# A state-space phase in which the product with C is made on transposed states in four of sixteen turns

### Which function is being tuned?

```python
ts, Bm, Cm = split(conv @ xproj_w)        # 64, 16, 16 columns
delta = softplus(ts @ dt_w + dt_b)
A = -exp(A_log)
def step(state, inp):
    h_t, d_t, g_t, B_t, C_t = inp
    dA = exp(A[None, :, :] * d_t[:, :, None])
    new = dA * state + d_t[:, :, None] * B_t[:, None, :] * h_t[:, :, None]
    y = einsum('bin,bn->bi', new, C_t) + D * h_t
    return new, y * g_t
_, ys = scan(step, zeros, (conv, delta, silu(gate), Bm, Cm))
out = ys @ out_w + out_b
```

### What does the change do?

In turns 1, 4, 7 and 13 of every half, VectorE makes only the two scans. TensorE transposes the states in two rounds of four 128x128 pieces into the bank TBANK (one of the three banks of the exp, whose ring now has two), ScalarE copies each round to SBUF in two passes with the column of C as its per-partition scale, and TensorE adds the pieces into YBANK by eight 128x128 products with the identity as the moving operand, which turns them back. C is transposed once a half ("ct", turn 9) for these scales. These turns need no broadcast of C. A scan that reuses the states' slots waits for the second round of transposes. Three preparation pieces ("bc"/"xn0" on ScalarE, "pow1" on GpSimd) move to other turns.

```diff
-        YBANK, CBANK, DABANK, PROD = banks[0:2], banks[2], banks[3:6], banks[6:8]
+        YBANK, CBANK, DABANK, TBANK, PROD = banks[0:2], banks[2], banks[3:5], banks[5], banks[6:8]
...
+        TURNED, CT_AT = (1, 4, 7, 13), 9
...
-            "tensor": [("h", -1), ("c0", 1), ("c1", 2), ("g", 3), ("ts", 6), ("bc", 7), ("dt", 8), ("result", 10), ("norm", 13)],
-            "scalar": [("h", 0), ("c0", 2), ("c1", 3), ("g", 5), ("silu", 6), ("ts", 7), ("xn0", 7), ("bc", 8), ("dt", 9),
+            "tensor": [("h", -1), ("c0", 1), ("c1", 2), ("g", 3), ("ts", 6), ("bc", 7), ("dt", 8), ("ct", CT_AT), ("result", 10), ("norm", 13)],
+            "scalar": [("h", 0), ("c0", 2), ("c1", 3), ("g", 5), ("silu", 6), ("ts", 7), ("bc", 8), ("xn0", 8), ("ct", CT_AT), ("dt", 9),
                        ("exp", 10), ("ln", 11), ("mid", 11), ("xn1", 12), ("norm", 14)],
             "vector": [("stats0", 2), ("stats1", 6), ("w", 11), ("result", 13)],
-            "gpsimd": [("y0", 1), ("y1", 2), ("pow0", 3), ("bias", 5), ("pow1", 7), ("rest", 9),
+            "gpsimd": [("y0", 1), ("y1", 2), ("pow0", 3), ("bias", 5), ("rest", 9), ("pow1", 10),
                        ("low", 12), ("sum", 12), ("delta", 13), ("du", 14)]}
         SSM_FIRST = {
-            "tensor": ("norm", "h", "c0", "c1", "g", "ts", "bc", "dt"),
...
-                    V.tensor_tensor_scan(D["st"][:, u % RING, :], DABANK[u % 3][:, :], D["dbu"][:, u % DBU_RING, :],
+                    if n - RING // 2 in TURNED:
+                        e.wait_ge(s_turn, turn_round(c, n - RING // 2, 1) + 1)
+                    elif c and n < RING // 2 and SSM_N + n - RING // 2 in TURNED:
+                        e.wait_ge(s_turn, turn_round(c - 1, SSM_N + n - RING // 2, 1) + 1)
+                    V.tensor_tensor_scan(D["st"][:, u % RING, :], DABANK[u % 2][:, :], D["dbu"][:, u % DBU_RING, :],
                                          D["last"][:, 2 * n + blk:2 * n + blk + 1] if c % 2 else 0.0,
                                          ALU.mult, ALU.add).then_inc(s_scan, 1)
                 if n == 0 and c:
                     finish(c - 1)
+                if n in TURNED:
+                    return
                 u = c * UNITS + 2 * n
                 e.wait_ge(s_scan, u + 2)
-                e.wait_ge(s_bc, c * SSM_N + n + 1)
+                e.wait_ge(s_bc, direct(c, n) + 1)
...
+                elif what == "ct":
+                    e.wait_ge(s_turn, ct_round(c) + 1)
+                    S.activation(D["CT"][:, c % 2, :, :], TBANK[:, 0:SUP * 32].rearrange("p (t n) -> p t n", n=32)[:, :, SSM_N:],
+                                 ACT.Copy).then_inc(s_turned, 1)
...
-                    if u >= 3:
-                        e.wait_ge(s_scan, u - 2)
-                    S.activation(DABANK[u % 3][:, :], D["delta"][:, c % 2, blk, :], ACT.Exp,
+                    if u >= 2:
+                        e.wait_ge(s_scan, u - 1)
+                    S.activation(DABANK[u % 2][:, :], D["delta"][:, c % 2, blk, :], ACT.Exp,
                                  scale=D["negA"][:, blk, n:n + 1]).then_inc(s_da, 1)
+                    if blk == 0 and n - 2 in TURNED:
+                        scaled(c, n - 2, 1)
+
+            def scaled(c, n, r):
+
+                u = c * UNITS + 2 * n + r
+                e.wait_ge(s_turn, turn_round(c, n, r) + 1)
+                if u >= RING:
+                    e.wait_ge(s_acc, u + 1 - RING)
+                for t in range(2):
+                    last = S.activation(D["sc"][:, u % RING, t * 2 * P:(t + 1) * 2 * P], TBANK[:, t * 2 * P:(t + 1) * 2 * P], ACT.Copy,
+                                        scale=D["CT"][:, c % 2, 2 * r + t, n:n + 1])
+                last.then_inc(s_turned, 1)
 
             def back(c, n):
+                if n in TURNED:
+                    scaled(c, n, 0)
                 if c % 2 == 0:
                     for blk in range(2):
                         u = c * UNITS + 2 * n + blk
@@ -1850,6 +1893,13 @@
                                                D["yb"][:, blk, :].rearrange("p (j s) -> p s j", s=SPB)[:, s, :],
                                                ssm_out_w[:, blk, :], start=(blk == 0), stop=(blk == 1))
                         ins.then_inc(s_out, 1)
+                    return
+                if what == "ct":
+                    e.wait_ge(s_evac, product(c, "bc") + 1)
+                    e.wait_ge(s_turned, ct_round(c))
+                    for t in range(SUP):
+                        last = T.transpose(TBANK[:, 32 * t:32 * (t + 1)], D["v0"][0:32, t * P:(t + 1) * P], ident[0:32, 0:32])
+                    last.then_inc(s_turn, 1)
                     return
                 xT = D["xT"][:, c % 2 * W:(c % 2 + 1) * W]
                 if what == "h" and c % 2 == 0:
@@ -1884,17 +1934,38 @@
                     last.then_inc(s_prod, 1)
 
             def front(c, n):
+                if n in TURNED:
+                    return
                 if n == 0:
                     e.wait_ge(s_low, c + 1)
-                e.wait_ge(s_mult, c * UNITS + 2 * n)
+                e.wait_ge(s_mult, 2 * direct(c, n))
                 T.matmul(CBANK[:, :], ssm_sel[:, n, :], D["bc"][:, c % 2, :], start=True, stop=True).then_inc(s_bc, 1)
 
             def back(c, n):
+                if n in TURNED:
+                    u = c * UNITS + 2 * n
+                    e.wait_ge(s_scan, u + 2)
+                    for r in range(2):
+                        e.wait_ge(s_turned, turn_round(c, n, r))
+                        for t in range(2):
+                            for blk in range(2):
+                                last = T.transpose(TBANK[:, (2 * t + blk) * P:(2 * t + blk + 1) * P],
+                                                   D["st"][:, (u + blk) % RING, (2 * r + t) * P:(2 * r + t + 1) * P], ident[:, :])
+                        last.then_inc(s_turn, 1)
+                    for r in range(2):
+                        e.wait_ge(s_turned, turn_round(c, n, r) + 1)
+                        for t in range(2):
+                            for blk in range(2):
+                                last = T.matmul(YBANK[blk][:, (2 * r + t) * P:(2 * r + t + 1) * P],
+                                                D["sc"][:, (u + r) % RING, (2 * t + blk) * P:(2 * t + blk + 1) * P], ident[:, :],
+                                                start=False, stop=False)
+                        last.then_inc(s_acc, 1)
+                    return
                 if n == 0:
                     e.wait_ge(s_y, c * 2)
                 for blk in range(2):
                     u = c * UNITS + 2 * n + blk
-                    e.wait_ge(s_mult, u + 1)
+                    e.wait_ge(s_mult, 2 * direct(c, n) + blk + 1)
                     T.matmul(YBANK[blk][:, :], ident[:, :], D["sc"][:, u % RING, :], start=(n == 0),
                              stop=(n == SSM_N - 1)).then_inc(s_acc, 1)
 
```

More of the change, by code:

```diff
@@ L177, in build @@
         ssm.update({n: sb("ssm_" + n, shape, dt, region) for n, shape, dt in (
-            ("ts", [SSM_R, W], FP32), ("r", [96, W], FP32), ("bc", [96, 2, W], BF16), ("xn2", [P, 2, SUP, C], FP32),
+            ("CT", [P, 2, SUP, SSM_N], FP32), ("ts", [SSM_R, W], FP32), ("r", [96, W], FP32), ("bc", [96, 2, W], BF16), ("xn2", [P, 2, SUP, C], FP32),
             ("delta", [P, 2, 2, W], FP32), ("du", [P, 2, 2, W], FP32), ("bs", [P, 2, 2, W], FP32), ("dbu", [P, 6, W], FP32),
@@ L262, in build @@
         s_last = sem("s_last")
+        s_turn = sem("s_turn")
+        s_turned = sem("s_turned")
         (s_const, s_neg, s_sel, s_rms, s_nb, s_prod, s_evac, s_silu, s_rest, s_mid, s_low, s_ez, s_exp, s_w, s_ln, s_sum, s_delta, s_du,
@@ L1474, in rnn_tensor, with direct, ct_round, turn_round @@
             opening(7)
-        YBANK, CBANK, DABANK, PROD = banks[0:2], banks[2], banks[3:6], banks[6:8]
+        YBANK, CBANK, DABANK, TBANK, PROD = banks[0:2], banks[2], banks[3:5], banks[5], banks[6:8]
         UNITS, RING, DBU_RING, HALVES_S = 2 * SSM_N, 4, 6, 2 * NB
         GROUP, GROUPS = 2, SSM_N // 2
+        TURNED, CT_AT = (1, 4, 7, 13), 9
+        def direct(c, n):
+            return c * (SSM_N - len(TURNED)) + n - sum(q < n for q in TURNED)
+        def ct_round(c):
+            return (c and 1) + max(c - 1, 0) * (2 * len(TURNED) + 1) + (c and 2 * sum(q < CT_AT for q in TURNED))
+        def turn_round(c, n, r):
+            return 1 + c * (2 * len(TURNED) + 1) + 2 * TURNED.index(n) + r + (n > CT_AT and c < HALVES_S - 1)
         def result_banks(c):
@@ L1499, in build @@
         SSM_AT = {
-            "tensor": [("h", -1), ("c0", 1), ("c1", 2), ("g", 3), ("ts", 6), ("bc", 7), ("dt", 8), ("result", 10), ("norm", 13)],
-            "scalar": [("h", 0), ("c0", 2), ("c1", 3), ("g", 5), ("silu", 6), ("ts", 7), ("xn0", 7), ("bc", 8), ("dt", 9),
+            "tensor": [("h", -1), ("c0", 1), ("c1", 2), ("g", 3), ("ts", 6), ("bc", 7), ("dt", 8), ("ct", CT_AT), ("result", 10), ("norm", 13)],
```

(15 more changed lines are left out.)

### Where does the old version spend its time?

One profiled execution on the slowest core, in us unless ns is written; L12 is line 12 of the kernel. 1 busy time (PEld: TensorE's weight loads), 2 busy tenths in 40 slices (PEclk: granted clock), 3 DMA queues, 4 the chain that ended last, 5 costly groups with the idle time before them and its releaser, 6 DMA issues. The chain is left out here.

```text
span 2232.9 us, 29295 instructions
## 1 busy us (share of the span) xinstructions
PE 1874.7 (84%) x8108; PEld 1248.4 (56%) x8108; DVE 1610.3 (72%) x3588; ACT 1267.1 (57%) x2281; POOL 1204.8 (54%) x1050
## 2 busy tenths in 40 slices
PE   7789999977999999667888887768888699978888
PEld 5677767754777677223343343326666265656666
DVE  5756666663666766169989899997888655656887
ACT  5456666641566666556576665635665543324665
POOL 1335555531455555279887888753556124433555
PEclk9779999967999999889999999988999799977999
DMA  6023333300233333012121111112321000002223
GB/s 159 1 79 107 106 95 105 113 12 1 87 109 103 95 106 114 18 40 76 57 67 57 67 67 66 59 38 76 85 87 57 1 1 0 1 1 66 82 81 114
DMA packets 82807, 148.31 MB, mean 66 GB/s; under 512 B 14967, under 2 KB 22388, under 8 KB 82676
## 3 DMA queue, kind: packets, MB, share of 16 engines
q1 hardware_dynamic: 82676, 146.79, 21.0%
HBM read 143.07 MB, written 3.67 MB: 66 GB/s over the span
## 5 line engine op out<-in xcount | busy, mean ns | idle before, releaser
L876 POOL TENSOR_TENSOR mlp_hl<-mlp_h,mlp_hh 128x512 fp32r<-128x512 f32 x416 | 536.1, 1290 | 444.5 <-ACT mlp_hh L822 433.8
L822 ACT ACTIVATE mlp_hh<-mlp_h 128x512 fp32r<-128x512 f32 x416 | 261.9, 630 | 241.9 <-PE bank L894 132.0
L892 PE MATMUL bank<-mlp_xh,f_hi 128*128 128x512 f32 x800 | 339.6, 425 | 59.6 <-DVE mlp_h L756 50.9
L1712 POOL TENSOR_TENSOR ssm_dbu<-ssm_du,ssm_bs 128x512 f32<-128x512 f32 x256 | 317.9, 1273 | 30.6 <-DVE ssm_st L1615 30.6
L744 DVE SCALAR_TENSOR_TENSOR bank<-bank,bu_sb,mlp_sil 128x512 f32<-128x512 f32 x256 | 193.8, 757 | 181.0 <-ACT mlp_sil L834 176.8
L894 PE MATMUL bank<-mlp_xh,f_lo 128*128 128x512 f32 x800 | 319.2, 399 | 0.0
L893 PE MATMUL bank<-mlp_xl,f_hi 128*128 128x512 f32 x800 | 318.2, 398 | 0.0
L756 DVE TENSOR_TENSOR mlp_h<-bank,mlp_wb 128x512 f32<-128x512 f32 x384 | 265.6, 692 | 22.2 <-DVE bank L744 6.9
L1898 PE MATMUL bank<-ssm_sc,ident 128*128 128x512 f32 x512 | 269.0, 651 | 1.0 <-DVE ssm_sc L1627 1.0
L1804 ACT ACTIVATE bank<-ssm_delta,ssm_negA 128x512 f32<-128x512 f32 x256 | 171.1, 686 | 133.3 <-DVE ssm_st L1615 128.2
L892 PEld LDWEIGHTS bank<-mlp_xh,f_hi 128*128 128x128 f32 x800 | 153.6, 192 | 129.3 <-DVE mlp_h L756 78.7
(11 more groups left out here) (416 smaller groups left out, 3470.3 us busy)
## 6 DMA issues: line engine op xcount, KB each, us to landing
mlp_wb<-mlp_rows SPq DMA_DIRECT2D x512, 128.0 KB, 2.9
ssm_bs<-ssm_rows SPq DMA_DIRECT2D x64, 512.0 KB, 3.6
mlp_wb<-mlp_rows SPq DMA_DIRECT2D x128, 256.0 KB, 3.2
X<-in_L_attn_a_x SPq DMA_DIRECT2D x4, 512.0 KB, 5.7
out<-X SPq DMA_DIRECT2D x8, 256.0 KB, 3.6
st<-in_L_ffn_w SPq DMA_DIRECT2D x3, 512.0 KB, 5.0
mlp_rows<-mlp_wT SPq DMA_DIRECT2D x16, 64.0 KB
ssm_in_w<-in_L_attn_a_in_w SPq DMA_DIRECT2D x1, 256.0 KB
```

Of the source, the lines that this page charges most:

```text
L822: nc.scalar.activation(D["hh"][:, b, :], D["h"][:, b, :], ACT.Copy).then_inc(m_hh, 1)
L876: nc.gpsimd.tensor_tensor(D["hl"][:, b, :], D["h"][:, b, :], D["hh"][:, b, :].bitcast(FP32), ALU.subtract).then_inc(m_hl, 1)
L892: nc.tensor.matmul(dst, weights(k, q, 0), hi, start=start, stop=False)
L1712: G.tensor_tensor(D["dbu"][:, u % DBU_RING, :], D["du"][:, c % 2, blk, :], D["bs"][:, g % 2, n % GROUP, :], ALU.mult).then_inc(s_dbu, 1)
```

### How fast was the old version?

| quantity | value |
|---|---|
| median of 3 runs | 2232.13 us (2230.49 to 2232.6) |
| profiled execution, its time / its span | 2234.7 us / 2232.9 us |
| TensorE / VectorE / ScalarE / GpSimd busy, share of the span | 84% / 72% / 57% / 54% |
| mean granted TensorE clock, whole execution | 0.918 |
| stretch 1031.5 to 1500 us (turns of the state-space phase): TensorE busy | 372.6 of 468.5 us |
| same stretch: VectorE / ScalarE / GpSimd busy | 435.2 / 284.7 / 374.6 us |
| same stretch: granted TensorE clock | 0.93 |

### Faster or slower?

New time over old: 1.0221, so slower.

The change makes the kernel slower: 2283.8 us (2270.72 to 2289.66, 4 runs) against 2231.31 us (2228.67 to 2232.6, 4 runs), a ratio of 1.0221 with a 95% interval of 1.0195 to 1.0247, so 52.5 us by the medians. The profiled execution is the fastest of the four: 2270.72 us, span 2269.0 us.

The account below looks back on a forecast made before the run. VectorE was taken as almost without rest in the state-space phase; its 43.7 us saving alone would give 2188 us, but TensorE's delays made it a net loss of 24 us, so 2255 us, range 2208 to 2288.

Parts of the forecast that it names:

- The net of 3 us a half: State-space phase: VectorE's saving less the waits and TensorE's delays, about 3 us lost a half, 24 us over eight.
- TensorE's longer turns: Turned turns: 4.9 us of TensorE against 2.5 us for a direct turn, 2.4 us more, four times a half.
- VectorE's saved products: State-space phase: 8 of 32 products fall away in each half, 5.5 us a half, 43.7 us in all.
- TensorE's cost: A turned turn: eight transposes of 0.13 us, eight small products of two 0.24 us records each, 4.9 us.
- late broadcasts of C behind turns 1 and 4: Turns 1 and 4 delay TensorE some 3.5 us each, about 1 us slack; VectorE waits 6 us longer.
- The convolution: Turns 1 to 4: TensorE runs convolution and gate products back to back; turns 1 and 4 delay it some 3.5 us each.
- Turns 7 and 13: These two turned turns of each half give back at most 2 x 1.37 us.
- ScalarE's two passes: Half a turn's scale: two passes over 256 columns, some 0.5 us each, about 1.2 us with handing over.

### Why was the prediction wrong?

**The main cause.** The change is 52.5 us slower because ScalarE's list, worked through in order and one turn ahead of VectorE, makes the exps late: the scans wait 74.7 us for them instead of 1.2 us, which is more than the 41.0 us of products that VectorE no longer makes. The largest single part is the 64-column copy of transposed C, set ahead of the copies of "dt": ScalarE stood 22.4 us before it in seven halves, as TensorE makes C's transposes behind other work that it runs without a pause; with three quarters of the small sums left out these 22.4 us stayed. With that one piece moved behind the copies of "dt", and all work kept, the kernel took 2257.8 us instead of 2283.8, half of the loss; from the first scan to the last, where the loss is 42.7 us by the traces, 17.2 us came back. The Trainium skill says of such an engine, under PSUM — Partial Sum Buffer, Engine vs sequencer instructions, that "ScalarE/VectorE/GpSimdE queues are strict FIFO"; the trace agrees, with the copies of "dt" standing 2.23 us behind a copy that they don't need. After that move the scans still waited 56.8 us for exps.

**Direction and size.** Slower was forecast, with 2255 us, and came. The net of 3 us a half, 24 us in all, was less than half of the 52.5 us. The step that failed is the sum: it had TensorE's longer turns and VectorE's saved products, but no term for what the new pieces do to ScalarE's list. The transposed C, once a half, was not priced at all. Without its wait the kernel is 25.1 us slower than the kernel before (2257.8 us against 2232.7, measured together), close to the 24 us of the forecast, but that is luck and no proof of the terms the forecast had, as the next paragraphs show.

**TensorE's cost was too high.** The prediction took 0.24 us for each record of a small product, from products with strided operands, and 0.13 us for a transpose, 4.9 us for a turned turn. Measured: 75.1/512 = 0.147 and 42.6/256 = 0.166 us, so 16 x 0.147 + 8 x 0.166 = 3.7 us. In one turn 1 TensorE needed 4.3 us from the first transpose to the end of the sums, waits for the scale included, where the prediction added 1.2 us of waiting to its 4.9.

**Through which engine the delay comes.** The prediction had VectorE wait 6 us more a half for late broadcasts of C behind turns 1 and 4. The products' waits went from 16.7 to 12.0 us over the whole phase, so they did not grow at all. The convolution was late as said, but it showed before the scans of turn 5 (2.4 us in the mean of all halves, none before), by way of ScalarE, whose copy of the convolution stands ahead of the exps. Turns 1 to 5 lengthened by 1.5 us a half in all, turns 6 to 12 by 3.4. And those two turns are not where most of the loss sits: with them direct again and C's copy moved, the kernel still took 2252.0 us, 0.8% above the kernel before.

**Turns 7 and 13.** They were to give back up to 1.37 us each. Turn 13 gave 1.1 us in the even halves and 0.8 in the odd, but turns 14 and 15 then took 2.2 and 0.6 us more. Turn 7 became 0.7 to 0.8 us longer, since the exps of turn 8 stand behind two table loads (1.28 us each) and the silu of turn 6 on ScalarE, and no product covers them any more.

**What was right.** VectorE's saving was read rightly: its products fell by 41.0 us by the page of the profile, against 43.7 us forecast. ScalarE's two passes were put at about 1 us a round and take 0.84 us. Under ScalarE: Activation LUTs, What ACT_TABLE_LOAD costs, the Trainium skill gives 280 ns + 0.833 ns a column for an activation with one per-partition operand, and 93 ns of overlap between two; an estimate from that is 0.49 us for a pass over 256 columns and 0.89 us for two. The trace agrees within 6%, with 0.84 us for the pair. With the passes cut to 16 columns in seven of eight halves the kernel took 2267.7 us, 16 us less: the length of these passes is a second part of the loss.

**What stays open.** In traces the two parts add: with C's copy moved and the passes cut, the scans took 547.5 us, and 31.0 of the 42.7 us lost come back. By the times the second part, on top of the first, is not told from nothing (2251.3 us with both). Of the 11.7 us left, the third bank for the exp may account for 6.9: the kernel before with only that bank taken away had a stretch longer by this in one trace, but took 2237.9 us, with an interval that holds no change. The moved preparation pieces were not tested by themselves. "pow1" in turn 10 instead of 7 took away 10.3 us of waits, so the rest of the change costs more than the net loss; "xn0" in turn 8 instead of 7 stands ahead of exps for which the scans of turn 10 wait 1.66 us in three halves. What the small sums cost is open: without three quarters of them the kernel took 2269.7 us, but TensorE's clock was lower then, and the stretch of the scans fell by 2.9 us only.

### What carries over to other kernels?

When work moves from the busiest engine to others, read what stands behind each new piece in the receiving engine's list, not only how busy that engine is: a copy of 0.22 us that waits for another engine, in front of work that is ready, cost half of this loss. Read also how late that other engine reaches its part: here it had a backlog. A piece that waits belongs behind those that are ready, as late as its first user allows. Work removed from the busiest engine also removes the time in which its next input was made: an exp that was just in time behind two products is late without them.

### What did the runs show of the hardware?

Executions of one kernel go with the mean granted clock of TensorE: of 14 runs of the kernel before, the fastest took 2219.6 us at 0.929 and the slowest 2242.98 us at 0.913.

And less work on TensorE went with a slower rest of it. In the profiled execution with three quarters of the small sums left out the mean granted clock over the scans was 0.91 instead of 0.95, and the 384 records of the sums in direct turns took 207.9 us instead of 195.0. At one place eight records of the convolution took 5.30 us instead of 3.60, between 0.59 and 1.06 us each. Windows of the 5 us before these records and of the records themselves, the kernel without the sums first (us, busy us and instructions of TensorE, its weight loads, VectorE, ScalarE and GpSimd, granted clock, DMA):

```profile
1030.65:1035.65 5.00, 2.66 (x15) 1.53 (x14) 4.96 (x6) 4.02 (x8) 5.00 (x5) 1.00 0.11 30
1035.65:1040.95 5.30, 5.30 (x11) 2.19 (x10) 2.48 (x3) 0.21 (x1) 5.30 (x6) 0.68 0.26 92
```

and the changed kernel:

```profile
1037.19:1042.19 5.00, 3.33 (x25) 2.77 (x25) 4.96 (x6) 3.87 (x8) 5.00 (x5) 1.00 0.15 43
1042.19:1045.79 3.60, 3.60 (x11) 1.59 (x10) 1.82 (x2) 0.00 (x0) 3.60 (x4) 1.00 0.26 85
```

Without the sums TensorE had been busy 2.66 of the 5 us and the clock then fell to 0.68 over the eight records, a mix of 1.2 and 2.4 GHz; with them it had been busy 3.33 us and stayed at 1.00. The Trainium skill, under TensorE: Matmul & The Clock Gate, What's actually happening, says that the clock depends on how busy the engine has been; these two places agree.
